# Attention scores from stacked query parts: four full-height products per tile in place of six half-height ones

## What was changed

The high and the low part of the queries are stacked on the partitions (high on 0 to 63, low on 64 to 127), and the keys' high and low parts lie twice, once on each row half, for all 1024 keys. A product over 128 rows with the high keys is then high x high + low x high, and one with the low keys high x low + low x low: two for each half of the keys. GpSimd makes the low queries on the lower 64 partitions alone and waits for its own write; the key tiles are 1024 wide, with one buffer for the loaded keys in place of two.

```diff
@@ load_k (SyncE)
-                    if z >= 2:
-                        sp.wait_ge(k_low, z - 1)
-                    for half in range(2):
-                        cols = slice(half * CH, (half + 1) * CH)
-                        src = k_scr[..., :, cols].rearrange("i e t -> (i e) t")
-                        sp.dma_start(kf[D * half:D * half + D, b], src).then_inc(k_in[b], 16)
+                    if z >= 1:
+                        sp.wait_ge(k_low, z)
+                    src = k_scr[...].rearrange("i e t -> (i e) t")
+                    for part in range(2):
+                        sp.dma_start(kf[D * part:D * part + D], src).then_inc(k_in, 16)
@@ score (TensorE)
-                    for k in range(6):
-                        half = k % 2
-                        rows = slice(D * half, D * half + D)
-                        q_part, k_part = ((0, k_hi), (0, k_lo), (1, k_hi))[k // 2]
-                        lhs = qa[rows, hf, q_part, h, (j % 4) * P:(j % 4 + 1) * P]
-                        ins = pe.matmul(ps[:, 2 * (u % 2) + half, :], lhs, k_part[rows, b, :], start=(k < 2), stop=(k >= 4))
+                    lhs = qa[:, hf, h, (j % 4) * P:(j % 4 + 1) * P]
+                    for n, k_part in enumerate((k_hi, k_lo)):
+                        for half in range(2):
+                            ins = pe.matmul(ps[:, 2 * (u % 2) + half, :], lhs, k_part[:, b, half * CH:(half + 1) * CH],
+                                            start=(n == 0), stop=(n == 1))
                     ins.then_inc(s_ready, 1)
@@ q_high, key_high (ScalarE)
-                    act.activation(qa[:, y % 2, 0], qf[:, y % 2], ACT.Copy).then_inc(q_hi, 1)
+                    act.activation(qa[:, y % 2], qf[:, y % 2], ACT.Copy).then_inc(q_hi, 1)
...
-                    act.activation(k_hi[:, z % 2], kf[:, z % 2], ACT.Copy).then_inc(k_high, 1)
+                    act.activation(k_hi[:, z % 2], kf[:], ACT.Copy).then_inc(k_high, 1)
@@ q_low, key_low (GpSimd)
-                    pool.tensor_tensor(qa[:, y % 2, 1], qf[:, y % 2], f32(qa[:, y % 2, 0]), ALU.subtract).then_inc(q_lo, 1)
+                    pool.tensor_tensor(qa[D:P, y % 2], qf[D:P, y % 2], f32(qa[D:P, y % 2]), ALU.subtract).then_inc(q_lo, 1)
...
-                    pool.tensor_tensor(k_lo[:, z % 2], kf[:, z % 2], f32(k_hi[:, z % 2]), ALU.subtract).then_inc(k_low, 1)
+                    pool.tensor_tensor(k_lo[:, z % 2], kf[:], f32(k_hi[:, z % 2]), ALU.subtract).then_inc(k_low, 1)
...
                     if q % 2 == 0 and q // 2 + 1 < NB:
+                        pool.wait_ge(w_shift, q + 1)
                         q_low(q // 2 + 1)
+                        pool.wait_ge(q_lo, q // 2 + 2)
@@ buffers
-        qa = sb("qa", [P, 2, 2, 2, CH], F32R, qk_room)
-        k_hi = sb("k_hi", [P, B, CH], F32R, qk_room)
-        k_lo = sb("k_lo", [P, B, CH], F32R, qk_room)
-        kf = sb("kf", [P, B, CH], F32, qk_room)
+        qa = sb("qa", [P, 2, 2, CH], F32R, qk_room)
+        k_hi = sb("k_hi", [P, B, T], F32R, qk_room)
+        k_lo = sb("k_lo", [P, B, T], F32R, qk_room)
+        kf = sb("kf", [P, T], F32, qk_room)
```

More of the change, by code:

```diff
@@ L965, in attention_phase @@
             q_lo = sem("q_lo", c)
-            k_in = [sem(f"k_in{n}", c) for n in range(2)]
+            k_in = sem("k_in", c)
             k_high = sem("k_high", c)
@@ L1013, in load_k @@
                     g, b = z // 2, z % 2
-                    if z >= 2:
-                        sp.wait_ge(k_low, z - 1)
-                    for half in range(2):
-                        cols = slice(half * CH, (half + 1) * CH)
-                        src = k_scr[g // 4, b, 32 * (g % 4):32 * (g % 4) + 32, :, cols].rearrange("i e t -> (i e) t")
-                        sp.dma_start(kf[D * half:D * half + D, b], src).then_inc(k_in[b], 16)
+                    if z >= 1:
+                        sp.wait_ge(k_low, z)
+                    src = k_scr[g // 4, b, 32 * (g % 4):32 * (g % 4) + 32].rearrange("i e t -> (i e) t")
+                    for part in range(2):
+                        sp.dma_start(kf[D * part:D * part + D], src).then_inc(k_in, 16)
                 def load_q(y):
@@ L1062, in _ @@
                 load_q(1)
-                load_k(1)
                 for y in range(NB + 2):
@@ L1070, in _ @@
                         load_r(y - 1)
-                    if y < NB and y % 4 == 3 and y // 4 + 2 < 2 * HKV:
-                        load_k(y // 4 + 2)
+                    if y < NB and y % 4 == 0 and y // 4 + 1 < 2 * HKV:
+                        load_k(y // 4 + 1)
                     if y + 1 == NB:
@@ L1164, in q_high @@
                     need(act, s_ready, 8 * (y - 1))
-                    act.activation(qa[:, y % 2, 0], qf[:, y % 2], ACT.Copy).then_inc(q_hi, 1)
+                    act.activation(qa[:, y % 2], qf[:, y % 2], ACT.Copy).then_inc(q_hi, 1)
                 def key_high(z):
-                    act.wait_ge(k_in[z % 2], 32 * (z // 2 + 1))
+                    act.wait_ge(k_in, 32 * (z + 1))
                     need(act, s_ready, 32 * (z - 1))
-                    act.activation(k_hi[:, z % 2], kf[:, z % 2], ACT.Copy).then_inc(k_high, 1)
+                    act.activation(k_hi[:, z % 2], kf[:], ACT.Copy).then_inc(k_high, 1)
                 q_high(0)
@@ L1300, in q_low @@
                     pool.wait_ge(q_hi, y + 1)
-                    pool.tensor_tensor(qa[:, y % 2, 1], qf[:, y % 2], f32(qa[:, y % 2, 0]), ALU.subtract).then_inc(q_lo, 1)
+                    pool.tensor_tensor(qa[D:P, y % 2], qf[D:P, y % 2], f32(qa[D:P, y % 2]), ALU.subtract).then_inc(q_lo, 1)
                 def key_low(z):
                     pool.wait_ge(k_high, z + 1)
-                    pool.tensor_tensor(k_lo[:, z % 2], kf[:, z % 2], f32(k_hi[:, z % 2]), ALU.subtract).then_inc(k_low, 1)
+                    pool.tensor_tensor(k_lo[:, z % 2], kf[:], f32(k_hi[:, z % 2]), ALU.subtract).then_inc(k_low, 1)
                 q_low(0)
+                pool.wait_ge(q_lo, 1)
                 key_low(0)
```

## The program it belongs to

```python
q = apply_rope((x @ W_q).reshape(B, T, H, D), freqs)
k = apply_rope((x @ W_k).reshape(B, T, HKV, D), freqs)
...
a_s = softmax(einsum('bhtd,bhsd->bhts', q, kx) * scale)      # all keys
out_s = einsum('bhts,bhsd->bhtd', a_s, vx)
logits = einsum('bhtd,bhsd->bhts', q, kx) * scale            # the 64 last keys
a_w = softmax(where(allowed, logits, -inf))
out_w = einsum('bhts,bhsd->bhtd', a_w, vx)
out = (stacked(out_c, out_s, out_w) * gates).sum() @ W_o
return x + out * silu(ffn(x))
```

## Baseline

| what | value |
| --- | --- |
| time, median of 3 runs | 2216.47 us (2215.98 to 2218.38) |
| the profiled execution | 2213.16 us, span 2211.4 us |
| TensorE matmul busy | 2121.3 us (96%) |
| TensorE weight load busy | 1548.2 us (70%) |
| VectorE / ScalarE / GpSimd busy | 78% / 64% / 50% |
| granted TensorE clock, mean | 0.981 of full speed |
| L1097, score products with high keys | 2048, 395.9 us busy |
| L1097, score products with low keys | 1024, 203.9 us busy |
| L1105, transposes | 4096, 561.6 us busy |
| L1121, value products | 4096, 498.3 us busy |

### Its profile

How to read it: one execution, slowest core, us unless ns; L and a number is a source line. 1 busy time by engine, 2 the same in 40 slices (tenths; PEclk the granted TensorE clock), 3 DMA queues, 4 the chain that set the end, 5 groups by cost and what they waited for, 6 DMA issues and landing times. The chain is left out here.

```text
span 2211.4 us, 39882 instructions
## 1 busy us (share of the span) xinstructions
PE 2121.3 (96%) x14945; PEld 1548.2 (70%) x14945; DVE 1717.5 (78%) x2692; ACT 1407.6 (64%) x2482; POOL 1097.9 (50%) x1367
## 2 busy tenths in 40 slices
PE   5799998999977999999999999999999999999988
PEld 5688886777754666666666666666666666666667
DVE  8777775078857888888888888888888888888555
ACT  2344442023336887888887878787878788888543
POOL 1000003144425766666766666667676666666400
PEclk7999999999997999999999999999999999999999
DMA  4000009225441221212222212121212121211265
GB/s 119 1 1 1 1 1 216 57 100 186 181 183 57 64 64 64 68 59 68 64 64 64 64 64 69 59 70 62 67 61 68 59 74 54 74 54 60 76 201 184
DMA packets 118255, 171.58 MB, mean 78 GB/s; under 512 B 34096, under 2 KB 44720, under 8 KB 117936
## 3 DMA queue, kind: packets, MB, share of 16 engines
q1 hardware_dynamic: 101136, 150.16, 21.6%
q10 hardware_dynamic: 16928, 18.88, 2.7%
HBM read 111.25 MB, written 57.74 MB: 76 GB/s over the span
## 5 line engine op out<-in xcount | busy, mean ns | idle before, releaser
L1210 DVE TENSOR_REDUCE nmax<-ps 128x1 f32<-128x1024 f32 x512 | 623.1, 1217 | 61.1 <-PE ps L1097 55.3
L1160 ACT ACTIVATE pt<-ps 128x512 f32<-128x512 f32 x768 | 461.8, 602 | 219.1 <-PE ps L1105 211.3
L1152 ACT ACTIVATE prob<-ps,nmax 128x1024 f32<-128x1024 f32 x512 | 571.9, 1117 | 9.9 <-DVE wl L1213 9.6
L1105 PEld LDWEIGHTS ps<-ident_sb,prob 128*128 128x128 f32 x4096 | 439.5, 141 | 194.4 <-issue 155.5
L1105 PE MATMUL ps<-ident_sb,prob 128*128 128x128 f32 x4096 | 561.6, 280 | 3.7 <-ACT pt L1160 3.7
L1121 PE MATMUL ps<-pt,v_all 128*64 128x256 f32 x4096 | 498.3, 385 | 0.9 <-DVE pt L1234 0.9
L1097 PE MATMUL ps<-k_hi,qa 64*128 64x512 f32 x2048 | 395.9, 422 | 24.1 <-POOL k_lo L1305 14.9
L1121 PEld LDWEIGHTS ps<-pt,v_all 128*64 128x64 f32 x4096 | 271.8, 136 | 154.3 <-issue 42.5
L784 POOL TENSOR_TENSOR rope_ab<-rope_tu 128x1024 f32<-128x1024 f32 x40 | 95.6, 2392 | 451.3 <-DVE rope_tu L881 450.3
L1234 DVE COPY pt<-ps 128x512 f32<-128x512 f32 x256 | 177.0, 691 | 162.0 <-PE ps L1105 161.9
L1292 POOL TENSOR_TENSOR prob<-prob,wl 128x192 f32<-128x192 f32 (+1 forms) x512 | 279.0, 578 | 10.0
(11 more groups left out here) (139 smaller groups left out, 2935.2 us busy)
## 6 DMA issues: line engine op xcount, KB each, us to landing
qf<-q_scr SPq DMA_DIRECT2D x256, 128.0 KB, 2.8
q_scr<-rope_ab SPq DMA_DIRECT2D x32, 512.0 KB, 3.1
c_scr<-c_st ACTq DMA_DIRECT2D x32, 512.0 KB, 2.7
c_sb<-c_scr SPq DMA_DIRECT2D x64, 256.0 KB, 2.8
r_sb<-r_scr SPq DMA_DIRECT2D x128, 128.0 KB, 2.9
o_scr<-o_t SPq DMA_DIRECT2D x64, 256.0 KB, 2.0
o<-o_scr SPq DMA_DIRECT2D x64, 256.0 KB, 3.0
k_scr<-rope_ab SPq DMA_DIRECT2D x8, 512.0 KB, 7.2
```

The source lines that it names most:

```text
L1105: ins = pe.transpose(ps[:, 4 + half, (cc % 4) * P:(cc % 4 + 1) * P], prob[:, v % NU, cc * P:(cc + 1) * P], ident[:])
L1152: act.activation(prob[:, u % NU], ps[:, s0:s0 + 2, :].rearrange("p a n -> p (a n)"), ACT.Exp, bias=nmax[:, u % NU:u % NU + 1], accum_out=s ...
L1160: act.activation(pt_view(v, half), t_view(half), ACT.Copy).then_inc(t_free[half], 1)
L1210: dve.tensor_reduce(nmax[:, u % NU:u % NU + 1], src, X, ALU.max, negate=True).then_inc(max_done, 1)
```

## Expected

The prediction took TensorE to bound the attention stage through the length of its 256 rounds. Eight score steps of 0.227 us against 1.60 us before added 0.21 us a round, 54 us, giving 2270 us, range 2238 to 2325 us.

## On the chip

Run time went up by 1.4%.

The changed kernel takes 2247.32 us (median of 4 runs, 2245.74 to 2249.23) against 2216.23 us (2215.98 to 2218.38): 31 us more, a ratio of 1.0138 (95% interval 1.0121 to 1.0156). The profiled execution took 2248.5 us, its span is 2246.7 us.

What follows compares the result with a forecast made beforehand.

Steps and rivals of the forecast that it cites:

- likeliest case: Attention rounds: eight score steps of 0.227 us, nothing lost at the turns, add 0.21 us a round, 54 us; time 2270 us.
- TensorE sets the pace: Attention stage: TensorE is busy throughout, other engines keep 14 to 31% free, so the round of 5.53 us, 256 times, counts.
- Fewer products are not fewer steps: Scores of a round: twelve 64-row products run as six steps of about 0.235 us, eight 128-row products as eight of 0.227 us.
- What the turns give back: Changes between scores and other products: some 0.2 us a round; if it stays, a round grows 0.4 us, 104 us in all.
- the low end: Transposes ahead of the scores: if they also close up, about 0.1 us a round comes back and 28 us remain.
- The work beside the path: Key stages: doubled keys cost GpSimd about 1.2 us more in each of sixteen, within its free 30%; first keys add about 2 us.
- The way to no loss: Attention rounds: turns give back 0.3 us, products take 0.213 us, a round stays 5.5 us, time 2216 us; same 0.05.

## Afterwards

### Why the prediction was right

It gave 2270 us, 2238 to 2325 us, and 0.89 for slower; the time is 2247.32 us, in the range, on the side forecast, and 23 us under the likeliest case. The rise of 1.4% is clear of the noise but small: with the line drawn at 2% it counts as the same time, to which the prediction gave 0.05.

**TensorE sets the pace.** Right. From 720 to 2050 us it is busy throughout, before and after, at full granted clock; only in the first 50 us of the attention, with the first tiles on their way through the other engines, does it wait (in the kernel before it was busy 14.02 of the 20 us from 680 to 700 us). So the time goes by the length of a round, which is two tiles of scores with sixteen transposes and sixteen value products, 256 times over. A fourth pair of 64-row products for each tile of the kernel before, two steps more in a round, added 115.6 us; leaving out one of the four products of each tile of the changed kernel, two steps less, took away 110.8 us: 512 steps at 0.226 and 0.216 us each. A step is one product of 128 rows, or two products of 64 rows side by side.

**Fewer products are not fewer steps.** Right, and the main cause of the slowdown. The twelve 64-row products of a round ran two and two side by side, one on each row half, so they were six steps; the eight 128-row products are eight. A step of either shape costs about 0.22 us, so the two extra steps cost 111 to 116 us over the 256 rounds. In the kernel before, two products (x2) start every 0.23 us, in the changed one two every 0.46 us:

```profile
1403.11 0.40 PE L1097 MATMUL ps<-k_lo,qa 64*128 64x512 f32 x2
1403.34 0.64 PE L1097 MATMUL ps<-k_hi,qa 64*128 64x512 f32 x4
...
1407.27 1.09 PE L1105 MATMUL ps<-ident_sb,prob 128*128 128x128 f32 x8
```

The last of these rows is the group of transposes ahead of the next scores, at 1408.30 us.

**What the turns give back.** This term was mis-sized. The turns are the places in a round where TensorE goes from transposes to scores and back. The likeliest case counted 8 x 0.227 = 1.81 us for the scores in place of 1.60 us and nothing gained in the transposes beside them, which made +0.21 us a round or 54 us. The score stretch became 1.93 us, more than that, because its first two products take 0.55 us (1401.16 to 1401.71) and the later pairs 0.46 us; but the transposes ahead of it became 0.18 us shorter (1.03 to 0.85 us) and those behind it 0.05 us (1.02 to 0.97 us). A group ends here where the next one starts, so only the sum of the three counts: the round grew by 0.33 - 0.23 = 0.10 us in the two rounds compared (5.53 to 5.63 us), and by 0.12 us over the stage (30.8 us in 256 rounds). What the prediction named as the low end, about 0.1 us back from the transposes ahead and 28 us in all, is close to what happened, in part by luck: it had the scores 0.12 us and the gain of the transposes 0.13 us too small, and the two cancelled. The whole worth of one shape is measured: with six steps in both kernels, 128 rows instead of 64 saved 82.5 us (2219.03 to 2136.49), with eight steps 87.3 us (2334.62 to 2247.32), which is 0.32 to 0.34 us a round. Each effect is the same within 5 us whichever way the other stands: +111 to 116 us for the steps, -83 to -87 us for the shape. What they leave is 28 us against the kernel before at 2219.03 us, and 31 us against the same kernel at 2216.23 us in the runs beside the changed one; so a comparison across the two groups of runs is good to about 3 us.

| time, us | six steps | eight steps | two steps more |
| --- | --- | --- | --- |
| 64 rows, two products side by side | 2219.03 (before) | 2334.62 | +115.6 |
| 128 rows | 2136.49 | 2247.32 (after) | +110.8 |
| 128 rows in place of 64 | -82.5 | -87.3 | |

(2247.32 us was measured beside a kernel before of 2216.23 us, the others in a later group in which the kernel before took 2219.03 us. The 64-row kernel with eight steps adds low x low to the scores; the 128-row one with six leaves out the product with the low keys for half of the keys.)

**What the shape costs.** That it is the change of shape, and not fewer weight loads or the longer round, is shown by halving the rows of one score product per round in the changed kernel: the time rose from 2247.32 to 2336.73 us, 89.4 / 256 = 0.35 us for one way in and out, and the weight load again stood idle 0.36 us before that product and 0.25 us behind it, with as many weight loads as in the changed kernel. A visit of one 64-row product cost as much as the visit of twelve (0.32 to 0.34 us), so the price is that of the change and not of the products. Nor is it the longer round: with the fourth pair of 64-row products a round also took 5.97 us, and its transposes kept their 1.02 and 1.03 us. In steady rounds of the changed kernel the weights of the scores, and of the transposes behind them, load while the products ahead still run. The Trainium skill has this rule ("TensorEngine Tiling (Array Packing)", Key Properties): changing the tiling mode, not just the tile, drains TensorE. The traces here agree, and give it a price of 0.32 to 0.35 us per visit to 64 rows, in and out.

**The work beside the path.** Right that it costs little. The low part of the keys takes GpSimd 2.37 us in place of 1.28 us in each of sixteen stages, 1.09 us more where 1.2 us were forecast, and no TensorE product waited for it except the first. The weight load of that first score began 672.54 - 666.14 = 6.40 us after ScalarE began the first high queries, before 668.35 - 663.46 = 4.89 us: 1.5 us, where about 2 us were forecast.

**The way to no loss** needed products of 0.213 us and 0.3 us from the turns. The turns gave that (0.32 to 0.34 us a round), but the products did not. This way set eight steps of 0.213 us against six old ones of 0.235 us, only 0.29 us apart; in the trace the new products start 0.23 us apart (0.46 us for two), much as the old pairs do, and two steps more cost 0.43 to 0.45 us a round, which the turns did not pay.

### What to carry to other kernels

Count the steps of the array, not the products: two half-height products on different row halves are one step, so stacking them to fill the array saves steps only if fewer are left (here it made eight of six, +111 to 116 us). Count the changes of tile shape as well: each visit to 64 rows between 128x128 work cost 0.32 to 0.35 us here, about one and a half steps, and neighbours that keep one shape let the next weights load under the running products. A change that saves the visits pays even with as many steps (2136.49 against 2219.03 us with six), but the 83 to 87 us saved by the shape here did not pay for the steps added.

### What the runs showed of the hardware

A single product on half the rows is not cheaper than a full one where its neighbours are full: shrinking one of eight from 128 to 64 rows cost 0.35 us a round.

The price of a change of shape is not found in one place of the profile. Of the 0.34 us between the two kernels of eight steps, 0.18 us stand in the transposes ahead of the scores (1.03 to 0.85 us), 0.11 us in the score stretch (2.04 to 1.93 us) and 0.05 us in the transposes behind (1.02 to 0.97 us), while TensorE counts as 100% busy in all of them. In this profile only the idle time of the weight load points to it.

The values, with 128\*64 tiles, are a visit to another shape in all of these kernels, and the weight load stands idle ahead of them and behind them too (0.17 and 0.39 us in the changed kernel). What that visit costs was not measured.
